# The last 256 tokens of a spiking transformer layer in five pieces instead of three

## The chip, the cores and the metric

One Trainium2 chip, 8 cores. Each core runs the same program on its own sequence of 2048 tokens, and no core waits for another. The metric is the device time of the slowest core, in microseconds (us).

## What is computed

One pre-norm transformer layer with a spiking feed-forward part, on `x` of 8 x 2048 x 1024:

```python
x = x + attention(layernorm(x))   # 8 heads of 128, softmax over blocks of 64
x = x + ffn(layernorm(x))

def ffn(x):
    h = square(relu(x @ W_fc.T))      # 1024 -> 4096
    y = h @ W_proj.T                  # 4096 -> 1024
    mem = 0
    for _ in range(5):                # reset = mem > 1
        mem = 0.9 * mem + y - reset   # spike = (mem > 1) after the update
    return (number of spikes) / 5
```

## The kernel before, in words

Attention works on four blocks of 512 tokens, the feed-forward part on four tiles `t` of 512 tokens. Each tile first has 32 groups of 8 matmuls "up" (`up_group`, L298), then the "down" product for its four token tiles `tt` of 128 tokens. Down of one `tt` is 64 matmuls of 512 columns (`down_step`, L367): 32 chunks `fc` of the inner dimension times two halves of the 1024 output columns. Each is preceded by a load of 128 x 128 weights, which here is the chunk of h. Products go to `ps_y[tt % 2]`, a PSUM tile of 1024 columns in f32 (two banks of 512 columns); up and attention use the three banks `ps_m[0..2]` of 512 columns in turn.

For token tiles 0 to 2 of the last tile, and all those before, the two halves alternate within one loop over `fc`, so that both become ready together and one `full_y` count tells VectorE (L407). Only for the very last (`t == 3 and tt == 3`, L396 to L401) does the whole of half 0 come before half 1, and each raises `full_y`.

VectorE (DVE) turns `y` into the number of spikes by five comparisons with constant levels: `spike_count` is one instruction of L585 (is_gt), four of L588 (is_gt and add, into `acc_sb` in bf16), and one of L593 (acc/5 + x, into `xr[tt]`), six in a row on the same columns, each waiting for the one before. `outputs(t, tt)` runs it on 1024 columns after waiting for `full_y` and for the residual rows `xr[tt]`; the last `tt` runs it as two halves of 512 columns (L662 to L666).

The order of the work is written out by hand on each of the five engines. PE goes on to token tile n only when `free_y` says that the counting of n - 2 has read its PSUM tile (`y_free`, L352 to L359). Stores of tiles 0 to 2 are issued from POOL (L676). The last tile's stores are issued from SP: three whole rows of 512 KB (L774), then two halves of 256 KB (L778), each waiting for `ve_out`; SP then waits until everything has landed (L781). ScalarE (ACT) and POOL have no work in the last 49 us, where only the down product of `t == 3` is left.

Of the kernel before, what the change touches and what calls it, by code (L numbers as in the profile page):

```python
# [69 lines left out]
def main_order():  # L70
    keys = []
    for b in range(-1, 4):
        keys += block_keys(b)
        if b >= 0:
            keys += [("o", b, tt, half) for tt in range(4) for half in range(2)]
    keys += [("up", 0, fc) for fc in range(EARLY_UP, 32)]
    for t in range(1, 4):
        keys += [("up", t, fc) for fc in range(32)]
    return {k: n for n, k in enumerate(keys)}


def ln_unit(b, s, first):


    if b <= 2 and s >= first and (s - first) % 4 == 0 and (s - first) // 4 < 4:
        return 4 * (b + 2) + (s - first) // 4
    return None


LN_STATS, LN_RSTD, LN_SCALE, LN_TURN = 2, 3, 4, 6  # L90
# [15 lines left out]
def build_nc():  # L106
# [11 lines left out]
    out_h = nc.dram_tensor("out", [T, D], F32, kind="ExternalOutput").ap()  # L118
# [8 lines left out]
    def at(name, offset, cols, dtype):  # L127
        return nc.alloc_sbuf_tensor_at(name, [128, cols], dtype, offset=base + offset)
# [21 lines left out]
    w2_sb = [at(f"w2_sb_{i}", a, 4096, BF16) for i, a in enumerate(w2_at)]  # L150
    xl = [at(f"xl_{i}", WORK + 65536 + 4096 * i, 1024, F32) for i in range(2)]
    xr = [at(f"xr_{i}", WORK + 73728 + 4096 * i, 1024, F32) for i in range(4)]
# [3 lines left out]
    acc_sb = at("acc_sb", WORK + 94208, 1024, BF16)  # L156
# [14 lines left out]
    ps_m = [e(nc.psum_tensor(f"ps_m{i}", [128, 512], F32)) for i in range(3)]  # L171
    ps_t = e(nc.psum_tensor("ps_t", [128, 1024], BF16))
    ps_y = [e(nc.psum_tensor(f"ps_y{i}", [128, 1024], F32)) for i in range(2)]
# [3 lines left out]
    def sem(name):  # L177
        return e(nc.semaphore(name))


    ld_xr = [sem(f"ld_xr{i}") for i in range(4)]
# [9 lines left out]
    st_last = sem("st_last")  # L191

    full_m = [sem(f"full_m{i}") for i in range(3)]
    free_m = [sem(f"free_m{i}") for i in range(3)]
# [3 lines left out]
    full_y, free_y = sem("full_y"), sem("free_y")  # L198
# [3 lines left out]
    ve_bqs, ve_eps, ve_out = sem("ve_bqs"), sem("ve_eps"), sem("ve_out")  # L202
# [3 lines left out]
    main_no = main_order()  # L206
# [8 lines left out]

    def emptied(key):
        return free_m[main_no[key] % 3], main_no[key] // 3 + 1

    def ln_source(i):

        if i < 4:
            return xr[i], (ld_xr[i], 16)
        return xl[i % 2], (ld_xl[i % 2], 16 * ((i - 4) // 2 + 1))
# [6 lines left out]
    def tensor_program(E):  # L230
# [127 lines left out]
            else:  # L358
                E.wait_ge(free_y, n - 1)  # L359

        def down_step(t, tt, fc, half):
            if tt == 0 and half == 0:
                E.wait_ge(ve_sq, 32 * t + fc + 1)
                if t == 0 and fc % 4 == 0:
                    E.wait_ge(ld_w2[fc // 4], 16)
            k0 = (fc % 4) * 1024 + half * 512
            return E.matmul(ps_y[tt % 2][:, half * 512:(half + 1) * 512],  # L367
                            h_sb[fc][:, tt * 128:(tt + 1) * 128],
                            w2_sb[fc // 4][:, k0:k0 + 512], start=(fc == 0), stop=(fc == 31))

        for i in range(4):
            turn_x(i)
# [17 lines left out]
        for t in range(4):  # L390
            if t > 0:
                for fc in range(32):
                    main(("up", t, fc))
            for tt in range(4):
                y_free(t, tt)
                if t == 3 and tt == 3:  # L396
                    for half in range(2):
                        for fc in range(32):
                            m = down_step(t, tt, fc, half)
                        m.then_inc(full_y, 1)  # L400
                    continue  # L401
                for fc in range(32):
                    if t < 3 and tt in (1, 2) and fc % 16 == 0:
                        turn_x(16 + 4 * (t + 1) + 2 * (tt - 1) + fc // 16)
                    for half in range(2):
                        m = down_step(t, tt, fc, half)
                m.then_inc(full_y, 1)  # L407


# [93 lines left out]
    def vector_program(E):  # L503
        steps = 0

        def chained(instruction):

            nonlocal steps
            steps += 1
            instruction.then_inc(ve_c, 1)  # L510
            return steps
# [68 lines left out]
        def spike_count(y, acc, x, before, last):  # L580


            if before > 0:
                E.wait_ge(ve_out, before)
            c = chained(E.tensor_single_scalar(acc, y, levels[0], ALU.is_gt))  # L585
            for level in levels[1:]:
                E.wait_ge(ve_c, c)
                m = E.scalar_tensor_tensor(acc, y, level, acc, ALU.is_gt, ALU.add)  # L588
                if level != levels[-1]:
                    c = chained(m)  # L590
            m.then_inc(free_y, 1)
            E.wait_ge(free_y, last)
            E.scalar_tensor_tensor(x, acc, 1.0 / NUM_STEPS, x, ALU.mult,  # L593
                                   ALU.add).then_inc(ve_out, 1)

        def outputs(t, tt):
            n = 4 * t + tt
            E.wait_ge(full_y, n + 1)
            E.wait_ge(ld_xr[tt], 16 * (5 + t))
            spike_count(ps_y[tt % 2][:], acc_sb[:], xr[tt][:], n, n + 1)  # L600
# [12 lines left out]
        for b in range(-1, 4):  # L613
            keys = block_keys(b)
            added = {}
            for s, key in enumerate(keys):
# [14 lines left out]
                if b >= 0 and s >= len(keys) - 4:  # L631
                    tt = s - (len(keys) - 4)
# [8 lines left out]
        for t in range(4):  # L641
            if t > 0:
                outputs(t - 1, 3)
                for fc in range(32):
                    square(t, fc)
            if t < 3:
                i = 20 + 4 * t
                ln_stats(i)
                ln_stats(i + 1)
                ln_scale(i)  # L650
                ln_scale(i + 1)
                ln_stats(i + 2)
                outputs(t, 0)
                ln_scale(i + 2)
                ln_stats(i + 3)
                ln_scale(i + 3)
            else:
                outputs(t, 0)
            outputs(t, 1)
            outputs(t, 2)  # L660

        E.wait_ge(ld_xr[3], 16 * 8)  # L662
        for half in range(2):
            hs = slice(half * 512, (half + 1) * 512)
            E.wait_ge(full_y, 16 + half)
            spike_count(ps_y[1][:, hs], acc_sb[:, hs], xr[3][:, hs], 15, 16 + half)  # L666


    def gpsimd_program(E):
# [53 lines left out]
    def sync_program(E):  # L723
        def rows(src, j):
            return src[j * 128:(j + 1) * 128, :]

        def xl_load(i):
            src = rows(x_h, i) if i < 16 else rows(x2_h, i - 16)
            if i >= 6:
                E.wait_ge(ve_xn, i - 1)  # L730
            if i >= 16:
                E.wait_ge(st_x2[i % 4], 16 * ((i - 16) // 4 + 1))
            E.dma_start(out=xl[i % 2][:], in_=src).then_inc(ld_xl[i % 2], 16)

        def xr_load(k, tt):

            src = rows(x_h, 4 * k + tt) if k < 4 else rows(x2_h, 4 * (k - 4) + tt)
            if 0 < k < 5:
                E.wait_ge(st_x2[tt], 16 * k)
            elif k > 4:  # L740
                E.wait_ge(st_out[tt], 16 * (k - 4))
            E.dma_start(out=xr[tt][:], in_=src).then_inc(ld_xr[tt], 16)

        for tt in range(4):
            xr_load(0, tt)
        E.wait_ge(ld_wk[0], 16)
        for i in range(4, 8):
            xl_load(i)
        E.dma_start(out=bo_sb[:], in_=bass.AP(bo_h.tensor, 0, [[0, 128], [1, 1024]])).then_inc(ld_bo, 16)
        xl_load(8)  # L750
        xl_load(9)

        for b in range(3):
            for i in (4 * b + 10, 4 * b + 11):
                xl_load(i)
            if b > 0:
                for tt in range(4):
                    xr_load(b, tt)
            for i in (4 * b + 12, 4 * b + 13):
                xl_load(i)  # L760
        for tt in range(4):
            xr_load(3, tt)
        for t in range(4):
            if 0 < t < 3:
                for i in (4 * t + 20, 4 * t + 21):
                    xl_load(i)
            for tt in range(4):
                xr_load(4 + t, tt)
            if t < 3:
                for i in (4 * t + 22, 4 * t + 23):  # L770
                    xl_load(i)
        for tt in range(3):
            E.wait_ge(ve_out, 13 + tt)
            E.dma_start(out=rows(out_h, 12 + tt), in_=xr[tt][:]).then_inc(st_last, 16)  # L774
        for half in range(2):
            hs = slice(half * 512, (half + 1) * 512)
            E.wait_ge(ve_out, 16 + half)
            E.dma_start(out=rows(out_h, 15)[:, hs], in_=xr[3][:, hs]).then_inc(st_last, 16)  # L778
        for tt in range(4):
            E.wait_ge(st_out[tt], 16 * 3)  # L780
        E.wait_ge(st_last, 16 * 5)  # L781

    with nc.Block() as block:
        @block.tensor
# [68 lines left out]
```

## Time and profile before

| | |
|---|---|
| three runs | 739.16, 741.18, 878.29 us; median 741.18 us |
| profiled execution | 740.5 us, span of its slowest core 739.0 us |
| spans of the 8 cores | 730.7 to 739.0 us |
| granted TensorE clock by core | 0.992 to 0.998 of full |
| PE busy | 709.6 us, 96% of the span |
| DVE busy | 368.7 us, 50% of the span |

The profiled execution's own time is 1.5 us above its span; the span runs from the first to the last instruction of the slowest core. Engines: PE is TensorE's matmuls, PEld its weight loads, DVE VectorE, ACT ScalarE, POOL GpSimd, SPq the queue of SyncE, from which these stores are issued. L367 is line 367 of the kernel. In a timeline a line gives start, duration, engine, source line, operation, output and input, and the count of merged instructions; brackets hold the idle time ahead and what ended it. PE's durations are 379 ns for each matmul of 512 columns, but they overlap; the rate is read from the starts.

### The profile page before, as it was taken

Reading aid. Unit: us, or ns where it says so; the run is one execution under the profiler, and the core shown is the slowest. Engines: PE = TensorE matmul, PEld = TensorE weight load, DVE = VectorE, ACT = ScalarE, POOL = GpSimd, SP = SyncE. Lnnn points to the kernel's source line nnn. Section 1 sums busy time; section 2 is a strip of 40 time slices with the busy share of each in tenths; the row PEclk is TensorE's granted clock in tenths of the full one; section 3 lists DMA queues with packets and bytes.
Section 4 is the critical chain, followed back from the end, with each engine's and each line's share of the span. In section 5 each row is a group of like instructions: output and inputs, shape, how many; then the busy total and the mean of one; then the engine's idle time right before and its main releaser. Section 6 shows DMA issues by size and latency. Waiting matters only on the chain.

```text
span 739.0 us, 10891 instructions; the slowest of 8 cores (730.7 to 739.0 us)
## 1 busy us (share of the span) xinstructions
PE 709.6 (96%) x3904; PEld 330.7 (45%) x3904; DVE 368.7 (50%) x632; ACT 195.9 (27%) x353; POOL 26.6 (4%) x53
## 2 busy tenths in 40 slices
PE   1979999999999999999999999999999999999996
PEld 1433454444445444444444444444444444444442
DVE  4222766565576556633656224556223656321357
ACT  3340561263056024312201332111332110332000
POOL 5000000000001000000000000000000000000000
PEclk9998999999999999999999999999999999999998
DMA  7999144257218999479321101221101121100001
GB/s 162 197 199 201 39 116 103 97 136 208 106 40 235 175 205 246 108 201 226 99 74 59 56 1 57 81 92 57 58 1 43 51 81 57 58 0 2 28 29 57
DMA packets 18771, 74.63 MB, mean 101 GB/s; under 512 B 2208, under 2 KB 2208, under 8 KB 16288
## 3 DMA queue, kind: packets, MB, share of 16 engines
q0 software_dynamic: 6768, 31.46, 22.3%
q1 hardware_dynamic: 9504, 34.08, 14.1%
q10 hardware_dynamic: 2448, 8.40, 2.9%
q8 instruction: 33, 0.54, 0.3%
q14 instruction: 18, 0.15, 0.1%
HBM read 82.33 MB, written 16.78 MB: 134 GB/s over the span
## 4 chain that ended last, share of the span: by engine, by line
PE 91%; DMA 6%; POOL 1%; DVE 1%; issue 0%; SPq 0%; DVEq 0%; POOLq 0%
PE ps_m L298 30%; PE ps_y L367 30%; PE ps_m L259 12%; PE ps_m L271 8%; PE ps_m L285 7%; DMA wv_sb<-Wv 5%; PE ps_t L241 2%; PE ps_y L320 1%; PE ps_y L348 1%; DMA xr<-x 1%; POOL wq_sb L671 1%; POOL wk_sb L671 1%; PE ps_t L332 0%; DVE acc_sb L588 0%; DVE acc_sb L585 0%
## 5 line engine op out<-in xcount | busy, mean ns | idle before, releaser
L298 PE MATMUL ps_m<-xn2t,w_sb 128*128 128x512 bf16 x1024 | 224.6, 379 | 0.0
L367 PE MATMUL ps_y<-w_sb,h_sb 128*128 128x512 bf16 x1024 | 223.6, 379 | 0.0
L367 PEld LDWEIGHTS ps_y<-w_sb,h_sb 128*128 128x128 bf16 x1024 | 99.7, 98 | 118.0
L298 PEld LDWEIGHTS ps_m<-xn2t,w_sb 128*128 128x128 bf16 x1024 | 98.9, 98 | 117.5
L440 ACT ACTIVATE h_sb<-ps_m 128x512 bf16<-128x512 f32 x128 | 76.5, 598 | 240.7 <-PE ps_m L298 240.7
L578 DVE TENSOR_TENSOR h_sb<-h_sb 128x512 bf16<-128x512 bf16 x128 | 53.4, 424 | 122.2 <-ACT h_sb L440 122.2
L588 DVE SCALAR_TENSOR_TENSOR acc_sb<-ps_y,acc_sb 128x1024 bf16<-128x1024 f32 (+1 forms) x68 | 79.0, 1162 | 7.1
L271 PE MATMUL ps_m<-wv_sb,xnt 128*128 128x512 bf16 x256 | 59.8, 390 | 5.7 <-DMA wv_sb<-Wv 5.7
L259 PE MATMUL ps_m<-xnt,wq_sb 128*128 128x512 bf16 x256 | 62.4, 388 | 1.4 <-ACT xnt L423 1.4
L259 PE MATMUL ps_m<-xnt,wk_sb 128*128 128x512 bf16 x256 | 60.8, 380 | 0.0
L585 DVE TENSOR_SCALAR acc_sb<-ps_y 128x1024 bf16<-128x1024 f32 (+1 forms) x17 | 19.8, 1163 | 82.0 <-PE ps_y L367 81.9
L285 PE MATMUL ps_m<-wo_sb,attn_sb 128*128 128x512 bf16 x256 | 55.9, 379 | 0.0
L433 ACT ACTIVATE q_sb<-ps_m,bqs_sb 128x512 bf16<-128x512 f32 x32 | 22.1, 689 | 88.5 <-PE ps_m L259 88.5
L271 PEld LDWEIGHTS ps_m<-wv_sb,xnt 128*128 128x128 bf16 x256 | 24.8, 100 | 35.8 <-issue 9.2
L285 PEld LDWEIGHTS ps_m<-wo_sb,attn_sb 128*128 128x128 bf16 x256 | 25.1, 98 | 30.2
L423 ACT COPY xn2t<-ps_t 128x1024 bf16<-128x1024 bf16 x16 | 16.2, 1012 | 79.4 <-PE ps_t L241 79.4
L573 DVE TENSOR_TENSOR xr<-ps_m,xr 128x512 f32<-128x512 f32 x32 | 22.1, 691 | 29.5 <-PE ps_m L285 29.5
L559 DVE CAST v_sb<-ps_m 128x512 bf16<-128x512 f32 x32 | 22.0, 689 | 28.1 <-PE ps_m L271 28.1
L241 PE MATMUL ps_t<-ident,xn 128*128 128x128 bf16 x256 | 21.1, 230 | 15.0 <-DVE xn L526 11.3
L259 PEld LDWEIGHTS ps_m<-xnt,wk_sb 128*128 128x128 bf16 x256 | 23.5, 98 | 26.6 <-issue 0.8
L259 PEld LDWEIGHTS ps_m<-xnt,wq_sb 128*128 128x128 bf16 x256 | 23.2, 99 | 27.1 <-issue 3.3
L516 DVE BATCH_NORM_STATS2 stat<-xl 128x6 f32<-128x512 f32 x28 | 19.2, 685 | 28.7 <-DMA xl<-x 28.7
(43 smaller groups left out, 347.9 us busy)
## 6 DMA issues: line engine op xcount, KB each, us to landing
xr<-x SPq DMA_DIRECT2D x32, 512.0 KB, 6.4
xl<-x SPq DMA_DIRECT2D x28, 512.0 KB, 4.8
w_sb<-Wfc POOLq DMA_DIRECT2D x8, 1024.0 KB, 11.8
x<-xr ACTq DMA_DIRECT2D x16, 512.0 KB, 3.2
w_sb<-Wpr POOLq DMA_DIRECT2D x8, 1024.0 KB, 29.6
out<-xr POOLq DMA_DIRECT2D x12, 512.0 KB, 2.9
wq_sb<-Wq POOLq DMA_DIRECT2D x8, 256.0 KB, 17.4
wk_sb<-Wk POOLq DMA_DIRECT2D x8, 256.0 KB, 19.0
```

The source lines that it names most:

```text
L241: m = E.transpose(ps_t[:, c * 128:(c + 1) * 128], xn[i % 2][:, c * 128:(c + 1) * 128], ident[:])
L259: m = E.matmul(bank(key)[:], w_sb[:, k0:k0 + 128], xnt[p % 2][:, c * 512:(c + 1) * 512], start=(c == 0), stop=(c == 7))
L271: m = E.matmul(bank(key)[:], xnt[p % 2][:, c * 512 + tt * 128:c * 512 + (tt + 1) * 128], wv_sb[:, k0:k0 + 512], start=(c == 0), stop=(c == 7))
L285: m = E.matmul(bank(key)[:], attn_sb[:, h * 512 + tt * 128:h * 512 + (tt + 1) * 128], wo_sb[:, k0:k0 + 512], start=(h == 0), stop=(h == 7))
L298: m = E.matmul(bank(key)[:], w1_sb[fc // 4][:, k0:k0 + 128], xn2t[t % 2][:, c * 512:(c + 1) * 512], start=(c == 0), stop=(c == 7))
L367: return E.matmul(ps_y[tt % 2][:, half * 512:(half + 1) * 512], h_sb[fc][:, tt * 128:(tt + 1) * 128], w2_sb[fc // 4][:, k0:k0 + 512], star ...
L433: m = E.activation(q_sb[:, h * 512:(h + 1) * 512], bank(key)[:], ACT.Identity, bias=bqs_sb[:, h:h + 1], scale=DKS)
L440: m = E.activation(h_sb[key[2]][:], bank(key)[:], ACT.Relu)
L559: E.tensor_copy(v_sb[:, v0:v0 + 512], bank(key)[:]).then_inc(emptied(key)[0], 1)
L573: E.tensor_tensor(xr[tt][:, hs], bank(key)[:], xr[tt][:, hs], ALU.add).then_inc(emptied(key)[0], 1)
L578: E.tensor_tensor(h_sb[fc][:], h_sb[fc][:], h_sb[fc][:], ALU.mult).then_inc(ve_sq, 1)
L588: m = E.scalar_tensor_tensor(acc, y, level, acc, ALU.is_gt, ALU.add)
```

## The change

Token tile 2 of the last tile gets the treatment that token tile 3 had, and both are cut by a list `LAST` of (tile, first column, columns): two pieces of 512 for tile 2, and 512, 256 and 256 for tile 3. Each piece has its own 32 matmuls, over all `fc`, its own `full_y` count, its own six VectorE instructions and its own store. The number of matmul columns is the same; the last 512 columns take 64 matmuls of 256 columns in place of 32 of 512. The very last piece is written to the bank `ps_m[0]` instead of the bank of the piece before it, after a wait for that bank's last reader.

```diff
+LAST = [(2, 0, 512), (2, 512, 512), (3, 0, 512), (3, 512, 256), (3, 768, 256)]
...
+    def last_bank(piece):
+        tt, first, n = piece
+        return ps_m[0][:, 0:n] if piece == LAST[-1] else ps_y[tt % 2][:, first:first + n]
...
-        def down_step(t, tt, fc, half):
-            if tt == 0 and half == 0:
+        def down_step(out, t, tt, fc, first, n):
+            if tt == 0 and first == 0:
                 E.wait_ge(ve_sq, 32 * t + fc + 1)
                 if t == 0 and fc % 4 == 0:
                     E.wait_ge(ld_w2[fc // 4], 16)
-            k0 = (fc % 4) * 1024 + half * 512
-            return E.matmul(ps_y[tt % 2][:, half * 512:(half + 1) * 512],
+            k0 = (fc % 4) * 1024 + first
+            return E.matmul(out,
                             h_sb[fc][:, tt * 128:(tt + 1) * 128],
-                            w2_sb[fc // 4][:, k0:k0 + 512], start=(fc == 0), stop=(fc == 31))
+                            w2_sb[fc // 4][:, k0:k0 + n], start=(fc == 0), stop=(fc == 31))
...
                 y_free(t, tt)
-                if t == 3 and tt == 3:
-                    for half in range(2):
+                if t == 3 and tt >= 2:
+                    for piece in (piece for piece in LAST if piece[0] == tt):
+                        if piece == LAST[-1]:
+                            E.wait_ge(free_m[0], sum(n % 3 == 0 for n in main_no.values()))
                         for fc in range(32):
-                            m = down_step(t, tt, fc, half)
+                            m = down_step(last_bank(piece), t, tt, fc, *piece[1:])
                         m.then_inc(full_y, 1)
                     continue
...
-            outputs(t, 2)
-
-        E.wait_ge(ld_xr[3], 16 * 8)
-        for half in range(2):
-            hs = slice(half * 512, (half + 1) * 512)
-            E.wait_ge(full_y, 16 + half)
-            spike_count(ps_y[1][:, hs], acc_sb[:, hs], xr[3][:, hs], 15, 16 + half)
+            if t < 3:
+                outputs(t, 2)
+
+        for n, (tt, first, cols) in enumerate(LAST):
+            cs = slice(first, first + cols)
+            E.wait_ge(full_y, 15 + n)
+            E.wait_ge(ld_xr[tt], 16 * 8)
+            spike_count(last_bank((tt, first, cols)), acc_sb[:, cs], xr[tt][:, cs],
+                        max(14, 13 + n if n < 4 else 16), 15 + n)
...
-        for tt in range(3):
+        for tt in range(2):
             E.wait_ge(ve_out, 13 + tt)
             E.dma_start(out=rows(out_h, 12 + tt), in_=xr[tt][:]).then_inc(st_last, 16)
-        for half in range(2):
-            hs = slice(half * 512, (half + 1) * 512)
-            E.wait_ge(ve_out, 16 + half)
-            E.dma_start(out=rows(out_h, 15)[:, hs], in_=xr[3][:, hs]).then_inc(st_last, 16)
+        for n, (tt, first, cols) in enumerate(LAST):
+            cs = slice(first, first + cols)
+            E.wait_ge(ve_out, 15 + n)
+            E.dma_start(out=rows(out_h, 12 + tt)[:, cs], in_=xr[tt][:, cs]).then_inc(st_last, 16)
...
-        E.wait_ge(st_last, 16 * 5)
+        E.wait_ge(st_last, 16 * 7)
```

## Rows read from the trace of the kernel before

**Rows 1.** The page's head and its busy times by engine
```profile
span 739.0 us, 10891 instructions; the slowest of 8 cores (730.7 to 739.0 us)
...
PE 709.6 (96%) x3904; PEld 330.7 (45%) x3904; DVE 368.7 (50%) x632; ACT 195.9 (27%) x353; POOL 26.6 (4%) x53
```
**Rows 2.** Chain that ended last, from 690 us: start, duration, what
```profile
689.83 41.89 PE ps_y L367 x194
731.72 0.03 issue
...
731.88 0.70 DVE acc_sb L585
...
735.86 0.69 DVE xr L593
```
**Rows 3.** Timeline of the slowest core, 700 to 741 us: DVE and the stores
```profile
704.33 1.23 DVE L585 TENSOR_SCALAR acc_sb<-ps_y 128x1024 bf16<-128x1024 f32 x1 [5.94 <-PE ps_y L367]
...
710.97 1.23 DVE L593 SCALAR_TENSOR_TENSOR xr<-acc_sb,xr 128x1024 f32<-128x1024 bf16 x1
...
718.14 1.23 DVE L585 TENSOR_SCALAR acc_sb<-ps_y 128x1024 bf16<-128x1024 f32 x1 [5.94 <-PE ps_y L367]
...
724.78 1.23 DVE L593 SCALAR_TENSOR_TENSOR xr<-acc_sb,xr 128x1024 f32<-128x1024 bf16 x1
...
726.12 0.69 DVE L585 TENSOR_SCALAR acc_sb<-ps_y 128x512 bf16<-128x512 f32 x1
726.91 3.08 DVE L588 SCALAR_TENSOR_TENSOR acc_sb<-ps_y,acc_sb 128x512 bf16<-128x512 f32 x4
730.10 0.69 DVE L593 SCALAR_TENSOR_TENSOR xr<-acc_sb,xr 128x512 f32<-128x512 bf16 x1
730.86 6.10 SPq L778 DMA_DIRECT2D out<-xr  x2
731.88 0.69 DVE L585 TENSOR_SCALAR acc_sb<-ps_y 128x512 bf16<-128x512 f32 x1 [1.09 <-PE ps_y L367]
732.68 3.08 DVE L588 SCALAR_TENSOR_TENSOR acc_sb<-ps_y,acc_sb 128x512 bf16<-128x512 f32 x4
735.86 0.69 DVE L593 SCALAR_TENSOR_TENSOR xr<-acc_sb,xr 128x512 f32<-128x512 bf16 x1
```
**Rows 4.** The stores' queue on SP, 690 to 741 us: total wait, times, longest
```profile
SPq L777 <- DVE xr L593: 9.8, 2, 5.4
SPq L781 <- DMA out<-xr: 1.5, 1, 1.5
SPq L783 <- PEq L783: 0.2, 1, 0.2
```
**Rows 5.** PE's timeline, 577.5 to 593 us: matmuls of 128 and 512 columns
```profile
577.81 0.61 PE L241 MATMUL ps_t<-ident,xn 128*128 128x128 bf16 x8
578.26 7.07 PE L367 MATMUL ps_y<-w_sb,h_sb 128*128 128x512 bf16 x32
585.16 0.61 PE L241 MATMUL ps_t<-ident,xn 128*128 128x128 bf16 x8
```
**Rows 6.** Weight loads of those 128-column matmuls over the run: min/median/max
```profile
L241 PEld LDWEIGHTS ps_t<-ident,xn x256: 97/98/147, 11.3 to 600.2; 128*128 128x128 bf16 x128
```
**Rows 7.** Busy time by engine in a stretch of the end, with the granted clock
```profile
core 7: us, PE busy (x) PEld busy (x) DVE busy (x) ACT busy (x) POOL busy (x), PEclk, DMA share, GB/s
...
718.00:725.00 7.00, 7.00 (x34) 3.18 (x33) 6.34 (x6) 0.00 (x0) 0.00 (x0) 1.00 0.00 0
```
**Rows 8.** DVE's groups by shape: busy us, mean ns of one, idle before
```profile
L547 DVE TENSOR_TENSOR p_sb<-e_sb,rsum 128x256 bf16<-128x256 f32 x32 | 13.6, 426 | 3.3
L535 DVE TENSOR_TENSOR e_sb<-ps_y,nmax 128x256 f32<-128x256 f32 x32 | 13.6, 425 | 3.3
...
L553 DVE COPY pt_sb<-ps_t 128x256 bf16<-128x256 bf16 x32 | 9.0, 281 | 5.0 <-PE ps_t L332 4.6
...
L588 DVE SCALAR_TENSOR_TENSOR acc_sb<-ps_y,acc_sb 128x512 bf16<-128x512 f32 x8 | 5.5, 692 | 0.8
```
**Rows 9.** DMA issues from SP: KB each, median us from issue to landing
```profile
out<-xr SPq DMA_DIRECT2D x3, 512.0 KB, 2.6
...
out<-xr SPq DMA_DIRECT2D x2, 256.0 KB, 2.0
```

More of the change, by code:

```diff
@@ L405, in tensor_program @@
                     for half in range(2):
-                        m = down_step(t, tt, fc, half)
+                        m = down_step(ps_y[tt % 2][:, half * 512:(half + 1) * 512],
+                                      t, tt, fc, half * 512, 512)
                 m.then_inc(full_y, 1)
```

## The prediction

> **What bounds the kernel now.** I read the page's head first: PE is busy for 709.6 us of 739.0, DVE for half of it [rows 1]. The change leaves the matmul columns as they are, so only what lies behind the last matmul is open. The chain that ended last says what that is: from 689.83 us PE alone, up to 731.72, then only the six DVE instructions of the last half, the last of which starts at 735.86 and ends at 736.55 [rows 2, 3]. The timeline of the last 40 us gives the beats [rows 3]:
> - Token tile 2 is ready at 718.14, where DVE starts on its 1024 columns. The stretch from 704.33 to 718.14 is 13.81 us for 64 matmuls: 216 ns each.
> - DVE counts tile 2 until 726.01 (724.78 + 1.23) and starts the first half of tile 3 at 726.12. That half was ready at about 725.0, so it waited 1.1 us for DVE.
> - It ends at 730.79. The second half is ready at 731.88 (DVE waits 1.09 us for PE), and ends at 736.55: 4.67 us for six instructions of 512 columns.
> - SP issues the last store of 256 KB at 736.63 (the merged row starts at 730.86 and ends at 736.96, and an issue takes 0.33). Landing takes 2.0 us [rows 9], so 738.63, and 0.37 us of closing waits lead to the span's end at 739.0. Of that landing SP's own view shows 1.5 us as waiting [rows 4].
>
> So the tail behind PE is 4.67 us of counting, 0.08 to the issue, 2.0 to land and 0.37 to close: 7.1 us in 739, about 1%. The change can take something from the first and third terms, and nothing else.
>
> **The change part by part.** Call the pieces A (tile 2, columns 0 to 511), B (the rest of tile 2), C (tile 3, first half), D and E (256 columns each).
>
> *PE.* A, B and C are 32 matmuls of 512 columns each. Only their order changes for A and B; the last tile of before already ran half by half and took 731.88 - 718.14 = 13.74 us for 64, no more than 13.81 for the alternating order [rows 3]. So B is ready at 718.14, A half a tile earlier, about 711.3, and C at 718.14 + 13.74/2 = 725.01. D and E are 64 matmuls of 256 columns, which this kernel has nowhere. I bound them by the nearest shapes at a granted clock of 1.00, the 2.4 GHz level [rows 7]: 8 of 128 columns take 578.26 - 577.81 = 0.45 us, 56 ns each, and 32 of 512 take 585.16 - 578.26 = 6.90 us, 216 ns each [rows 5]. The line between them is 56.3 + 128 x (215.6 - 56.3)/384 = 109.4 ns at 256 columns; I take it, since both ends lie on one line with an offset of only 3 ns. D is then ready at 725.01 + 3.50 = 728.51 and E at 732.01, against 731.88: 0.13 us later for the same columns. The new wait ahead of E is for the last read of ps_m[0], an up product of more than 50 us before; what is queued behind it are E's 32 matmuls, and it costs nothing.
>
> At this place the Trainium skill speaks against the change. What the rows show: weight loads of 98 ns each [rows 6] belong to matmuls that start every 56 ns [rows 5], so the loads overlap each other's matmuls at a stretch shorter than D's and E's. The Trainium skill, TensorE: Matmul & The Clock Gate (section The mechanism, of its Part 3 on packing), says that a weight load overlaps matmuls in flight only when their row groups differ; here all use the whole array. By that rule each of the 64 would take load plus matmul. The trace disagrees so far, but only with transposes; I keep it as a rival, priced from rows below.
>
> *DVE.* Six instructions on 1024 columns become twelve on 512; six on 512 become twelve on 256. The first: A is ready at 711.3, but DVE is busy with tile 1 until 712.20 (710.97 + 1.23) [rows 3]. A starts at 712.31 with the 0.11 us between two countings (726.01 to 726.12) and ends at 716.98, before B is ready: it is hidden, with 1.16 us to spare. B runs from 718.14 to 722.81, where before the whole of tile 2 ran to 726.01. DVE now waits for C: 725.01 to 729.68, 1.1 us sooner than before. An instruction of 256 columns isn't in this form before; the nearest are a two-input one that reads PSUM in f32, 425 ns, one that writes bf16 from f32, 426 ns, and they fit the forms that are there (512 columns 692, 1024 columns 1225: 1.04 ns a column, so 426 at 256) [rows 3, 8]. From 512 columns the start-to-start distance is 0.80 (731.88 to 732.68), 0.10 above the duration. A piece of 256 is 6 x 0.426 + 5 x 0.10 = 3.06 us. Ends for the range: 281 ns each, a bf16 copy of 256 columns (2.19 us a piece), and 692 ns each, as for 512 columns (4.65) [rows 8].
>
> Now the chain: C ends 729.68. D was ready at 728.51, so it starts at 729.79 and ends at 732.85. E was ready at 732.01, so it starts at 732.96 and ends at **736.02**. Before it was 736.55: 0.53 us are saved, not the 1.6 that the shorter last piece alone suggests (4.67 - 3.06), because behind C the limit is no longer PE: DVE is 0.95 us behind when E is ready. DVE's last row of work from C on is one chain without a gap.
>
> *Stores.* There are seven on SP in place of five, at 0.33 us of issue each, on a queue that is otherwise idle (9.8 us of waits for two stores) [rows 3, 4]. The stores of A to D land while DVE counts on: 256 KB took 2.0 us, and D's is issued 3.2 us ahead of E's. The last has 128 KB, in rows of 1 KB. 512 KB took 2.6 and 256 KB 2.0 [rows 9]; by bytes alone 128 KB would be 1.7, and at worst as long as 512 KB, 2.6. Below, two sizes allow nothing under 1.4, the offset of their line. I take 1.75, near the line but not on it, as the rows in DRAM are half as long: 0.25 us less. The Trainium skill, Perfetto Trace Analysis (section DMA Optimizations), warns that small DMAs, under 2 KB, carry a significant overhead per transfer; by that the last store would gain nothing. No row here has 1 KB stores.
>
> *Sum.* -0.53 - 0.25 = -0.8 us on the span: 738.2. The profiled execution is 740.5, so 740.5 - 0.8 = **739.7 us**. The median of the runs shown is 741.18, and the lowest 739.16: 740.5 lies between them, and the saving is smaller than their distance. All cores have the same tail, so the slowest stays the slowest.
>
> **The rivals.**
> 1. *The last store gains nothing* (rows of 1 KB eat what fewer bytes give). For it: an offset of 1.4 us already outweighs the bytes. Against: the step of 0.6 us from 512 to 256 KB. Only the 0.53 remains: 740.0. At the worst end (2.6 us) it is 740.6, no gain at all.
> 2. *PE pays for 64 short matmuls* (the side of slower). Place: D and E. If load and matmul go one after the other, a step costs 98 + 109 = 207 ns; if each costs as much as one of 512 columns, 216. E is then ready at 725.01 + 64 x 0.207 = 738.26 or at 738.83, and PE is the last to be ready: the end of counting is 741.32 or 741.89, 4.8 to 5.3 us later than before. Less 0.25 for the store: 745.0 to 745.6. It decides from the point where 725.01 + 64 s + 3.06 exceeds 736.55 + 0.25, at s = 136 ns a matmul; up to 124 ns it costs nothing, as DVE is behind anyway. Against it: the 56 ns at 128 columns [rows 5, 6]. For it: these are transposes, and no plain product of 256 columns is in the trace.
> 3. *DVE's short instructions differ from 426 ns.* At 692 ns, D and E take 4.65 us each: 729.79 + 4.65 + 0.11 + 4.65 = 739.20, 2.65 later than before, less 0.25: 742.9. At 281 ns, D ends at 731.98, E starts at 732.09 and ends at 734.28: 2.27 sooner, with the store 738.0. Against both: four forms on one line [rows 3, 8].
> 4. *The tail does as worked out, but the rest of the run differs by more.* The first 730 us are untouched, but the cores' spans differ by 8.3 us [rows 1] and the two lower runs by 2.0. Then the measured time can be anywhere from 738 to 742.5 with the same tail; read by itself it would show nothing.
>
> **How the numbers follow.** Forecast 0.60 (739.7, its own range 739.2 to 740.2, if runs repeat); rival 1 0.12; rival 2 0.06; rival 3 0.06 (half each way); rival 4 0.16. For the range I leave out rival 2 and the outer part of rival 4, and take in both ends of rival 3: 737.8 to 742.9. Two per cent is 14.8 us, about what a measurement of this kernel can tell from no change; the whole tail behind PE is 7.1 us, and the worst rival costs 5. So faster by over 2%: 0.01, within: 0.98, slower: 0.01, the ends for something that no row here shows.
>
> **What would show it.** Right: DVE's timeline from C on has no idle time; D's instructions are near 426 ns; E starts about 1 us after PE's last matmul, and the pieces of 256 take 3.1 us each; DVE waits some 2.2 us between B and C (722.81 to 725.01); the last store lands in 1.7 to 1.8 us; PE's last 64 starts are 109 ns apart. Wrong: DVE's E waits for PE (then rival 2, seen in the starts of D's matmuls), instructions of 256 columns above 0.5 us, a landing of 2.0 us or more. If the tail behind C's ready mark (725.01 to the end, 14.0 us before) isn't 0.5 to 1.1 us shorter, the working is wrong whatever the total says.

## Result: 0.23% faster, twice what was forecast, and below the range

The changed kernel takes 736.29 us (median of 14 runs, 735.35 to 864.1), the kernel before 738.81 us (median of 14, 736.35 to 878.29, among them the three runs shown above). The ratio is 0.9977, with a 95% interval of 0.9966 to 0.9988: 1.7 us saved. It leaves out the two slow executions, at 864 us (where four of the cores had a granted clock of 0.84) and at 878 us. The two medians are 2.5 us apart, more than the 1.7 of the ratio; I go by the ratio. A second set gave 0.9974 [0.9959, 0.9989]. Forecast were 739.7 us, thus 0.8 us less than 740.5, a ratio of 0.9989.

The profiled execution took 736.52 us, its slowest core 735.0. Here is the timeline of DVE and the stores on that core, from token tile 1 of the last tile on (it answers to [rows 3]):

```profile
701.20 1.23 DVE L597 TENSOR_SCALAR acc_sb<-ps_y 128x1024 bf16<-128x1024 f32 x1 [5.94 <-PE ps_y L376]
...
709.17 0.69 DVE L597 TENSOR_SCALAR acc_sb<-ps_y 128x512 bf16<-128x512 f32 x1
...
713.15 0.69 DVE L605 SCALAR_TENSOR_TENSOR xr<-acc_sb,xr 128x512 f32<-128x512 bf16 x1
713.92 19.39 SPq L792 DMA_DIRECT2D out<-xr  x5
715.01 0.69 DVE L597 TENSOR_SCALAR acc_sb<-ps_y 128x512 bf16<-128x512 f32 x1 [1.16 <-PE ps_y L376]
...
718.99 0.69 DVE L605 SCALAR_TENSOR_TENSOR xr<-acc_sb,xr 128x512 f32<-128x512 bf16 x1
721.91 0.69 DVE L597 TENSOR_SCALAR acc_sb<-ps_y 128x512 bf16<-128x512 f32 x1 [2.23 <-PE ps_y L376]
...
725.89 0.69 DVE L605 SCALAR_TENSOR_TENSOR xr<-acc_sb,xr 128x512 f32<-128x512 bf16 x1
726.50 0.42 DVE L597 TENSOR_SCALAR acc_sb<-ps_y 128x256 bf16<-128x256 f32 x1
727.02 2.01 DVE L600 SCALAR_TENSOR_TENSOR acc_sb<-ps_y,acc_sb 128x256 bf16<-128x256 f32 x4
729.14 0.42 DVE L605 SCALAR_TENSOR_TENSOR xr<-acc_sb,xr 128x256 f32<-128x256 bf16 x1
729.48 0.42 DVE L597 TENSOR_SCALAR acc_sb<-ps_m 128x256 bf16<-128x256 f32 x1
730.01 0.42 DVE L600 SCALAR_TENSOR_TENSOR acc_sb<-ps_m,acc_sb 128x256 bf16<-128x256 f32 x1
730.89 1.48 DVE L600 SCALAR_TENSOR_TENSOR acc_sb<-ps_m,acc_sb 128x256 bf16<-128x256 f32 x3 [0.46 <-DVE acc_sb L600]
732.48 0.42 DVE L605 SCALAR_TENSOR_TENSOR xr<-acc_sb,xr 128x256 f32<-128x256 bf16 x1
```

Piece A starts at 709.17, B at 715.01, C at 721.91, D at 726.50, E at 729.48, and DVE ends at 732.90. Measured from B's start (the mark at which tile 2 is ready, 718.14 before), DVE ends after 17.89 us, before after 736.55 - 718.14 = 18.41. The span ends 19.99 us after the mark, before 20.86: on this core the tail is 0.87 us shorter, to within 0.1, as spans are given to 0.1 us. I call that stretch, from the mark to the span's end, the tail, and all that is ahead of it the front. Averaged over the 8 cores of each profile the tails are 20.00 and 20.79 us: 0.79 less.

PE's timeline and the stores of the same core, the latter with KB each and median us to landing (they answer to [rows 5, 9]):

```profile
725.00 3.66 PE L376 MATMUL ps_m<-w_sb,h_sb 128*128 128x256 bf16 x32
```
```profile
out<-xr SPq DMA_DIRECT2D x3, 256.0 KB, 2.0
out<-xr SPq DMA_DIRECT2D x2, 128.0 KB, 1.7
```

The 32 matmuls of E fill 3.66 us with one matmul's 272 ns at their end, so 31 starts lie (3.66 - 0.27)/31 = 109 ns apart. The last store lands in 1.7 us, 0.3 sooner than one of 256 KB.

**The front.** The slowest core's span fell by 4.0 us between the two profiles, of which the tail is 0.87. The rest is there long before the place of the change. PE's first matmul of q, DVE's first addition of the output projection, and the count of tile 1 in the last tile, in the kernel before (core 7):

```profile
20.43 1.86 PE L259 MATMUL ps_m<-xnt,wq_sb 128*128 128x512 bf16 x4 [1.35 <-ACT xnt L423]
```
```profile
125.23 0.68 DVE L573 TENSOR_TENSOR xr<-ps_m,xr 128x512 f32<-128x512 f32 x1
```

and in the changed kernel (core 2):

```profile
20.88 1.44 PE L268 MATMUL ps_m<-xnt,wq_sb 128*128 128x512 bf16 x3 [1.35 <-ACT xnt L435]
```
```profile
122.10 0.68 DVE L585 TENSOR_TENSOR xr<-ps_m,xr 128x512 f32<-128x512 f32 x1
```

From that addition to the count of tile 1 it is 704.33 - 125.23 = 579.10 us before and 701.20 - 122.10 = 579.10 after: the same to 10 ns. PE's first matmul of q is even 0.45 us later in the changed kernel, so the whole difference of these two fronts, 3.13 us, arises between 21 and 125 us. (Four other cores of the changed kernel's profile lost some 0.9 us behind that point; in the repeat b_again all eight took 579.1.) What PE waited for there, in the changed kernel's waits (total us, times, longest):

```profile
PE ps_t L250 <- DVE xn L538: 11.7, 1, 11.7
PE ps_t L250 <- ACT xnt L435: 3.7, 3, 1.2
PE ps_m L280 <- DMA wv_sb<-Wv: 3.4, 1, 3.4
```

Before, the wait for the weights Wv was 2.3 us longer, as this row of its waits shows:

```profile
PE ps_m L271 <- DMA wv_sb<-Wv: 5.7, 1, 5.7
```

The cores of one execution differ in the same way. In the kernel before, core 6 has no wait for Wv and makes that first addition at 116.96, core 7 waits 5.7 us and makes it at 125.23. It isn't the only such wait: core 4 of b_again makes it at 124.8 without any wait for Wv, after 17.7 us of waits for DVE's xn, where core 6 has 10.0.

On one core the difference could be chance. Whether it is was the second question of the experiments.

### The profile page after: what moved, and what is told of

The parts are those of the page before. It is cut to its first block, busy times and chain, and to the rows that moved or that the text cites. A ratio compares the mean times of both kernels' runs of the same rounds, so it can differ in the third digit from the quotient of the medians.

```text
span 735.0 us, 10914 instructions; the slowest of 8 cores (730.5 to 735.0 us)
## 1 busy us (share of the span) xinstructions
PE 702.7 (96%) x3861; PEld 333.6 (45%) x3936; DVE 370.6 (50%) x644; ACT 195.4 (27%) x353; POOL 26.7 (4%) x53
## 4 chain that ended last, share of the span: by engine, by line
PE 89%; DMA 6%; DVE 2%; issue 1%; POOL 1%; ACT 0%; DVEq 0%; SPq 0%; ACTq 0%; POOLq 0%
PE ps_m L307 30%; PE ps_y L376 29%; PE ps_m L268 11%; PE ps_m L280 8%; PE ps_m L294 7%; DMA wv_sb<-Wv 5%; PE ps_t L250 2%; DMA xr<-x 1%; PE ps_y L329 1%; PE ps_y L357 1%; DVE acc_sb L600 1%; POOL wq_sb L685 1%; POOL wk_sb L685 1%; PE ps_t L341 0%; DVE acc_sb L597 0%
## 5 line engine op out<-in xcount | busy, mean ns | idle before, releaser
L376 PE MATMUL ps_y<-w_sb,h_sb 128*128 128x512 bf16 (+1 forms) x1003 | 218.8, 376 | 1.1
L600 DVE SCALAR_TENSOR_TENSOR acc_sb<-ps_y,acc_sb 128x1024 bf16<-128x1024 f32 (+2 forms) x72 | 78.6, 1092 | 7.5
L268 PE MATMUL ps_m<-xnt,wq_sb 128*128 128x512 bf16 x248 | 60.6, 386 | 2.4 <-ACT xnt L435 1.4
L280 PE MATMUL ps_m<-wv_sb,xnt 128*128 128x512 bf16 x251 | 58.1, 386 | 3.9 <-DMA wv_sb<-Wv 3.4
L268 PE MATMUL ps_m<-xnt,wk_sb 128*128 128x512 bf16 x246 | 59.1, 380 | 1.2 <-issue 1.0
L597 DVE TENSOR_SCALAR acc_sb<-ps_y 128x1024 bf16<-128x1024 f32 (+2 forms) x18 | 19.6, 1091 | 78.8 <-PE ps_y L376 78.7
L538 DVE TENSOR_SCALAR xn<-xl,mv,rstd 128x1024 bf16<-128x1024 f32 x28 | 22.7, 812 | 19.9 <-ACT rstd L430 18.9
```

Source lines behind the costliest of these rows:

```text
L268: m = E.matmul(bank(key)[:], w_sb[:, k0:k0 + 128], xnt[p % 2][:, c * 512:(c + 1) * 512], start=(c == 0), stop=(c == 7))
L280: m = E.matmul(bank(key)[:], xnt[p % 2][:, c * 512 + tt * 128:c * 512 + (tt + 1) * 128], wv_sb[:, k0:k0 + 512], start=(c == 0), stop=(c == 7))
L376: return E.matmul(out, h_sb[fc][:, tt * 128:(tt + 1) * 128], w2_sb[fc // 4][:, k0:k0 + n], start=(fc == 0), stop=(fc == 31))
L538: E.tensor_scalar(xn[i % 2][:], src[:], mv[i % 2][:, 0:1], rstd[i % 2][:, 0:1], ALU.subtract, ALU.mult).then_inc(ve_xn, 1)
```

## Experiments

Each kernel ran with the kernel before on one chip; ratios are to that, with 95% intervals. Every execution also lists the span of each core, and tails are means over the 8 cores of a profile. From both I split each kernel's gain: the mean span of the 8 cores, less that of the kernel before, is the change of the tail plus that of the front. What stands behind +- is a standard error.

**a_same**, the kernel before against itself, no edit.

> The kernel before, once more, against itself. Tail theory (the change acts only behind the ready mark of token tile 2, and takes 0.87 us there): ratio 1.000, the tail from the start of tile 2's counting to the span's end again 20.9 us on every core; the slowest core and its wait for the Wv weights will differ from the profile shown. Rival (the front of the run is drawn anew each time and that explains what the change moved beyond 0.9 us): the same ratio, but medians of two sets of runs of one program that lie up to 1 us apart, and PE's wait for Wv on the slowest core anywhere between 0 and 6 us.

Ratio 1.0005 [0.9988, 1.0022], tail 20.82 us, and the mean over cores is the same to 0.01 us. Two sets of one program agree within their error: half the ratio's interval is 1.3 us, and the mean over cores has a standard error of 0.13.

**b_again**, the changed kernel once more.

> The changed kernel once more. Tail theory: ratio 0.9988 (0.87 us of 738), tail on every core 20.0 us, with a gap of 0.46 us inside the last piece on all of them. Rival (the changed program also shifts the front, by 0.8 us and more): ratio 0.9977 or less again, and the start of piece B's counting averaged over cores 0.8 us or more sooner than the start of tile 2's counting in a_same.

Ratio 0.9974, tail 19.98. The mean of the cores is 732.26 us against 733.97 of before, 1.70 +- 0.10 less: 0.81 from the tail and 0.9 from the front. The tail is as the tail theory has it, and the gap of 0.46 us is there on all cores; that the tail is all is refuted. The rival's other sign isn't there: in the two profiles B's mark is only 0.2 us sooner than that of a_same (712.52 against 712.75, means over cores), not 0.8. One execution can't decide it: the mean over cores varies from one execution of a_same to the next by 0.38 us (standard deviation). The front's 0.9 rests on twelve executions against 32.

**c_tile2**, the first part alone:

```diff
-LAST = [(2, 0, 512), (2, 512, 512), (3, 0, 512), (3, 512, 256), (3, 768, 256)]
+LAST = [(2, 0, 512), (2, 512, 512), (3, 0, 512), (3, 512, 512)]
...
-        E.wait_ge(st_last, 16 * 7)
+        E.wait_ge(st_last, 16 * 6)
```

> The first part alone: tiles 2 and 3 in four pieces of 512, the last 512 columns uncut. Tail theory: C ends 1.1 us sooner, but the last piece waits for PE as before: ready 13.74 after B's mark, counting 4.67, store of 256 KB in 2.0. The tail stays 20.9 us and the ratio 1.000. Rival (splitting tile 2 itself brings the gain): tail 20.0 to 20.4, ratio 0.9990.

Ratio 0.9992 [0.9976, 1.0007], tail 20.85 us. In its timeline (core 4) the last piece waits for PE:

```profile
725.19 0.69 DVE L597 TENSOR_SCALAR acc_sb<-ps_y 128x512 bf16<-128x512 f32 x1 [2.23 <-PE ps_y L376]
...
732.10 0.69 DVE L597 TENSOR_SCALAR acc_sb<-ps_m 128x512 bf16<-128x512 f32 x1 [2.23 <-PE ps_m L376]
```

DVE has 2.23 us to spare ahead of each, where before it was late at C. Splitting tile 2 alone gains nothing.

**d_quarters**, the second part alone:

```diff
-LAST = [(2, 0, 512), (2, 512, 512), (3, 0, 512), (3, 512, 256), (3, 768, 256)]
+LAST = [(3, 0, 512), (3, 512, 256), (3, 768, 256)]
...
-                if t == 3 and tt >= 2:
+                if t == 3 and tt == 3:
...
```

> The second part alone: tile 2 whole, tile 3 in 512, 256 and 256. Tail theory: DVE is late throughout. From tile 2's mark: its count ends at 7.87, C runs 7.98 to 12.65, D to 15.7 and E to 18.7, against 18.41 before; with a last store 0.3 us shorter the tail is 20.7 to 20.9 us, ratio 1.000; if the last piece also has the 0.4 us gap, 21.1. Rival (the shorter last piece brings its 1.6 us by itself): tail 19.0 to 19.3, ratio 0.998.

Tail 20.73 us, as expected: only 0.06 below before. On its slowest core (tile 2's mark at 714.12) DVE never rests from C on:

```profile
722.10 0.69 DVE L597 TENSOR_SCALAR acc_sb<-ps_y 128x512 bf16<-128x512 f32 x1
...
726.68 0.42 DVE L597 TENSOR_SCALAR acc_sb<-ps_y 128x256 bf16<-128x256 f32 x1
...
729.67 0.42 DVE L597 TENSOR_SCALAR acc_sb<-ps_m 128x256 bf16<-128x256 f32 x1
```

So neither part gives more than 0.06 us, and both together 0.79: tile 2 in halves makes DVE free for C, and the short last piece turns that into time. Yet the ratio is 0.9979 [0.9966, 0.9992], since the front fell by 0.9 us here too. By time alone one would have credited the quarters with the gain.

**e_one_store**, D and E stored together behind E.

```diff
         for n, (tt, first, cols) in enumerate(LAST):
+            if n == 3:
+                continue
+            if n == 4:
+                first, cols = 512, 512
             cs = slice(first, first + cols)
             E.wait_ge(ve_out, 15 + n)
...
```

> The changed kernel, but D and E stored together after E: 256 KB in place of 128 KB at the end. Theory (the short store lands 0.3 us sooner): landing 2.0 us, tail 20.3 us instead of 20.0. Rival (the end of the span has some other fixed cost and the store's size does not matter): tail 20.0.

Tail 20.31 against 19.98 to 20.00; the ratio is 0.9989 [0.9972, 1.0006]. The store's size is worth 0.3 us.

**f_wait_prev**: each piece first waits for the piece before it.

```diff
-                        max(14, 13 + n if n < 4 else 16), 15 + n)
+                        14 + n, 15 + n)
```

> The changed kernel, but each piece's counting first waits for the result of the piece right before it (the changed kernel lets D and E start while the piece before is still writing). Theory: between C and D and between D and E the start-to-start distance grows from 0.61 and 0.34 us to 0.80 and 0.53, the tail from 20.0 to 20.4 us. Rival (the distance is set by the engine, not by the wait): no difference.

Tail 20.41, 0.4 more than the changed kernel's; ratio 0.9978 [0.9964, 0.9992]. On its slowest core (5) C's last instruction, D's first, D's last and E's first start at

```profile
726.81 0.69 DVE L605 SCALAR_TENSOR_TENSOR xr<-acc_sb,xr 128x512 f32<-128x512 bf16 x1
727.61 0.42 DVE L597 TENSOR_SCALAR acc_sb<-ps_y 128x256 bf16<-128x256 f32 x1
...
730.25 0.42 DVE L605 SCALAR_TENSOR_TENSOR xr<-acc_sb,xr 128x256 f32<-128x256 bf16 x1
730.79 0.42 DVE L597 TENSOR_SCALAR acc_sb<-ps_m 128x256 bf16<-128x256 f32 x1
```

0.80 and 0.54 us apart, against 0.61 (725.89 to 726.50) and 0.34 (729.14 to 729.48) in the changed kernel. The looser wait, a detail of the diff, saves 0.19 and 0.20 us at the two places.

**g_uneven**: tile 3 in 448, 320 and 256 columns, D and E in two banks of ps_m.

```diff
-LAST = [(2, 0, 512), (2, 512, 512), (3, 0, 512), (3, 512, 256), (3, 768, 256)]
+LAST = [(2, 0, 512), (2, 512, 512), (3, 0, 448), (3, 448, 320), (3, 768, 256)]
...
```

> The changed kernel with tile 3 cut into 448, 320 and 256 columns, the last two in ps_m. Theory (behind C the changed kernel is bound by DVE, 1 us late): C is ready at 6.05 after B's mark and counted by 10.3, D ready at 10.4 and counted by 13.9, E ready at 13.9 and counted by 17.0, against 17.9 in the changed kernel (with its gap); tail 19.1 to 19.3 us with no gap, 19.5 with one; ratio to before 0.9976 or 0.7 us below the changed kernel. Rival (the last piece's length alone sets the end): no difference to the changed kernel, 20.0.

Tail 19.41 us, 0.6 below the changed kernel, on the 19.5 expected with the gap. C starts 6.05 us after B's mark. The ratio is 0.9967 [0.9951, 0.9983], the lowest of all kernels here, though its interval overlaps the changed kernel's; its mean over cores is 2.00 +- 0.12 us below before, the changed kernel's 1.70 +- 0.10. The bound behind C was DVE.

**h_shift**: four tiny instructions on DVE ahead of A.

```diff
+        for _ in range(4):
+            E.wait_ge(ve_c, chained(E.memset(rsum[:], 0.0)))
```

> The changed kernel with four added tiny memsets of an unused tile on DVE ahead of piece A, which has 1.1 us to spare. They cost under 0.8 us there and nothing behind. Theory (the 0.46 us gap inside the last piece is a place in DVE's instruction stream, where the next instructions have to be fetched): the gap comes the same number of instructions after the start of the program, that is four instructions sooner, two or three places into piece D's end or E's start, and the tail stays 20.0. Rival (the gap belongs to the instruction or the PSUM bank, with PE just finished): it stays between the second and third instruction of the last piece.

Tail 19.99; ratio 0.9973 [0.9955, 0.999]. The gap moved, on all 8 cores (core 5 is shown):

```profile
725.81 2.01 DVE L600 SCALAR_TENSOR_TENSOR acc_sb<-ps_y,acc_sb 128x256 bf16<-128x256 f32 x4
728.29 0.43 DVE L605 SCALAR_TENSOR_TENSOR xr<-acc_sb,xr 128x256 f32<-128x256 bf16 x1 [0.47 <-DVE acc_sb L600]
728.64 0.42 DVE L597 TENSOR_SCALAR acc_sb<-ps_m 128x256 bf16<-128x256 f32 x1
729.16 2.01 DVE L600 SCALAR_TENSOR_TENSOR acc_sb<-ps_m,acc_sb 128x256 bf16<-128x256 f32 x4
```

It stood ahead of E's third instruction, and stands now ahead of D's sixth. These are three instructions, but eight steps of DVE's program with the waits between them, and eight is what four memsets with a wait each add. The traces record the waits too. Counted with them, the gap is in front of DVE's 1340th record on every core of the changed kernel and of the seven other runs whose program is that long. So it belongs to a place in DVE's program, not to an operation or a bank. And the place is a regular one. Where a wait is fulfilled and the engine idle, the next instruction follows 0.05 us behind the wait; it follows only after 0.39 to 0.43 us at the records 188, 316, 1084, 1212 and 1340, on all cores of all runs, the kernel before included, and nowhere else. All five lie whole multiples of 128 apart. The kernel before ends with its 1319th record; the change makes the program 29 records longer and so brings such a place into its tail. That the fetch of the next instructions causes it fits, but isn't shown.

**Where the front comes from.** Next came kernels that leave the tail alone. **i_pe_cut** is the kernel before with only the last half's matmuls cut, one count and one store; **j_pad** is the kernel before with 32 small matmuls, whose result nobody reads, behind the last real one; **k_after_pad** is the same added to the changed kernel. The edit of the last two:

```diff
+        def pad(n):
+            E.wait_ge(free_m[1], sum(k % 3 == 1 for k in main_no.values()))
+            for i in range(n):
+                E.matmul(ps_m[1][:, 0:64], h_sb[i % 32][:, 0:128], w2_sb[0][:, 0:64],
+                         start=True, stop=True)
...
+        pad(32)
```

> The kernel before; only the last 512 columns' matmuls are 64 of 256 columns in place of 32 of 512, still with one count, one counting of 512 columns and one store. Over all undisturbed runs so far, the kernels with matmuls of 256 columns have a mean span of the 8 cores that is 0.7 us shorter than their tail explains, those without have not (before 734.0, a_same 734.0, c_tile2 734.0; d_quarters 733.0 with a tail only 0.1 us shorter). Theory 1 (the longer program of PE, 64 instructions more, is what goes with a sooner start of the steady part, ahead of 120 us): mean of the 8 cores 733.3 with a tail of 20.9 to 21.0 us, so that the mean over cores falls by 0.6 to 0.7 without any gain behind. Theory 2 (it comes from the further counting pieces and stores): mean 734.0 to 734.1, as before.

> The kernel before with 32 matmuls of 64 columns (64 PE instructions with their weight loads) added behind the last one, into a bank that nobody reads: they run beside the last counting. Tail 20.9 us in either theory. Theory 1 (the number of PE instructions, thus the size of the program, moves the front): mean of the 8 cores 733.3 against 734.0. Rival (the matmuls of 256 columns or the pieces do it): 734.0.

> The changed kernel with the same 64 PE instructions added behind its last matmul. Tail 20.0 us in either theory. If the front's gain grows or falls with the program's size, the mean of the 8 cores leaves the changed kernel's 732.3 to 732.5 by 0.5 us or more; if the size only has to pass a point, or has nothing to do with it, it stays.

i_pe_cut: 1.0003 [0.9981, 1.0026], with a tail of 20.89. j_pad: **0.9977** [0.9962, 0.9992] with a tail of 20.80, no shorter than before. Useless matmuls at the end give the same ratio as the change. k_after_pad: 0.9971 [0.9956, 0.9986], tail 19.98. So pieces and counts aren't needed for the front's gain; and the number of instructions alone, theory 1, fails at i_pe_cut, which has 64 more.

Was there a point just behind 64? **l_pad0** and **m_pad16** are `pad(0)` (only the wait) and `pad(16)` on the kernel before, **n_cut_pad2** is `pad(2)` on i_pe_cut, and **p_sp_waits** puts 65 fulfilled waits on SP:

```diff
+        for _ in range(65):
+            E.wait_ge(st_out[0], 16)
         E.wait_ge(st_last, 16 * 5)
```

> The kernel before with one added PE instruction at its end, a wait that is long fulfilled. Tail 20.8 us. Where the front's gain goes with passing a point in the size of PE's program (64 more instructions in i_pe_cut did nothing, 65 in j_pad and 65 to 67 in the cut kernels gave 0.7 us): mean of the 8 cores as before, within 0.2 us. If any change of the program's layout redraws it: it may differ by 0.5 us.

> The kernel before with 33 added PE instructions (16 matmuls of 64 columns, their loads and a wait), half of j_pad. Tail 20.8 us. By a point near 64: mean of the 8 cores as before, within 0.2 us. By a gain that grows with size: 0.3 us less than before. By a gain from whatever the added matmuls do after the last one: 0.7 less, as j_pad.

> i_pe_cut (which showed no gain at the front) with two more matmuls and a wait at PE's end, 69 added instructions in all. Tail 20.9 to 21.0 us. By a point near 64 instructions: mean of the 8 cores 0.7 us below before. Rival (i_pe_cut lacks something else that j_pad and the cut kernels have): as before, within 0.2 us.

> The kernel before with 65 added instructions on SP, all waits long fulfilled, ahead of its last wait: they run while the last store is on its way or before it, so the tail may grow by 0 to 2 us (65 waits at some 0.02 to 0.05 us each), which the trace will show apart. Front, by the size of the whole program: mean of the 8 cores 0.7 us less than the tail explains. By the size of PE's program alone: as before.

Ratios: 1.0006 [0.999, 1.0022], 1.0025 [1.001, 1.0039], 0.9989 [0.9976, 1.0002] and 1.004 [1.0024, 1.0055]. p_sp_waits' loss is its tail, 22.95 us, 2.2 more than before. The waits take longer than that, since part of them runs while the last store lands. The stores' issues on its slowest core (6):

```profile
728.49 6.09 SPq L778 DMA_DIRECT2D out<-xr  x2
```

They end at 734.58, and the span at 738.7: 4.1 us, where before it was 739.0 - 736.96 = 2.0. Of those 2.0, SP waited 1.5 us for the landing [rows 4], and its waits have no such row here. So the 65 waits fill 2.2 + 1.5 = 3.7 us, some 56 ns each. n_cut_pad2 went the way that the point near 64 asks for, by 0.5 us instead of 0.7; m_pad16 went against it, and against every one of its three forecasts. Last, repeats on another chip, and **r_after_pad16**, `pad(16)` on the changed kernel:

> j_pad once more, to see whether the front belongs to the program. If it does: mean of the 8 cores again 0.7 us below the kernel before of the same chip. If it belongs to the chip or the hour: anything within 0.5 us of it.

> m_pad16 once more. If the front belongs to the program: mean of the 8 cores again 0.5 us above the kernel before. If to the chip or the hour: anything within 0.5 us of it, not in that direction again.

> The changed kernel with 33 PE instructions added at its end. Its tail stays 20.0 us. If the 33 instructions of m_pad16 cost 0.5 us at the front whatever else the program holds: mean of the 8 cores 0.5 above the changed kernel, thus 0.9 to 1.0 below before. If only a point near 64 added instructions counts: 1.4 to 1.5 below before, as the changed kernel.

Ratios 0.9988 [0.9971, 1.0004], 1.0006 [0.9989, 1.0023], 0.9977 [0.9958, 0.9996]. All splits together, in us against the kernel before; the standard error of a mean over cores is 0.08 to 0.17, that of a tail under 0.05:

```
kernel          PE instr. added   mean of 8 cores   tail    front
a_same                  0             +0.01        +0.03   -0.02
c_tile2                 1             -0.01        +0.06   -0.07
p_sp_waits              0             +2.31        +2.16   +0.15
l_pad0                  1             +0.20         0.00   +0.20
m_pad16, m_again       33         +0.53, +0.32     +0.02   +0.51, +0.30
i_pe_cut               64             +0.13        +0.10   +0.03
j_pad, j_again         65         -0.67, -0.43     +0.01   -0.68, -0.44
b_again (the change)   65             -1.70        -0.81   -0.89
d_quarters             65             -0.94        -0.06   -0.88
e_one_store            65             -1.04        -0.48   -0.56
f_wait_prev            65             -1.03        -0.38   -0.65
h_shift                65             -1.61        -0.80   -0.81
g_uneven               66             -2.00        -1.38   -0.62
n_cut_pad2             69             -0.40        +0.09   -0.49
r_after_pad16          98             -1.21        -0.74   -0.47
k_after_pad           130             -1.46        -0.81   -0.65
```

(A matmul counts twice, with its weight load; a wait once.) The front goes with the program: the kernels built on the change have the gain on all three chips that they ran on, and both repeats kept their sign on another chip, though smaller, -0.44 for -0.68 and +0.30 for +0.51. (Each repeat alone is weak: j_again's 0.43 lies within the 0.5 us that was granted to chance beforehand, and both ratios have 1 in their interval.) It isn't made by what the change does to the tail: j_pad and d_quarters have it with a tail as before. All ten kernels with 65 or more added instructions on PE have it, none with 64 or fewer, a pattern seen first in these same runs; but 33 cost 0.3 to 0.5, so it is no plain function of size. r_after_pad16 decides nothing: its 1.21 lies between the 0.9 to 1.0 and the 1.4 to 1.5 of its two theories. What property of the program counts, and how it makes the first 120 us shorter, stays open.

## Why the prediction was wrong, step by step

- **The bound and the size of the tail: right.** Tail 0.79 us shorter on average, forecast 0.78 (0.53 and 0.25).
- **PE: right.** C is ready 6.90 us behind B (6.87), and a matmul of 256 columns takes 109 ns (109.4). Rival 2 falls. By the Trainium skill's rule in TensorE: Matmul & The Clock Gate (section The mechanism), that a weight load overlaps matmuls in flight only in other row groups, each would have cost 207 ns by the prediction's estimate; with 98 ns loads over the whole array and starts 109 ns apart the trace disagrees, now for products too. The same section also has loads into the background weight buffer pulled ahead of matmuls in flight, and with that the trace agrees.
- **DVE's short instructions: right**, 0.42 us; rival 3 falls. A is hidden, DVE waits 2.23 us between B and C (2.2).
- **The chain C, D, E: right in sum, by two misses that cancel.** D "starts at 729.79", 0.11 us behind C's end, took the spacing of before, where C waits for the result before it. The diff's `before` argument lets D and E start while the piece ahead is still writing: 0.19 us less twice, shown by f_wait_prev. Against that, the gap of 0.46 instead of 0.10 in E costs 0.36, and it breaks the sign "DVE's timeline from C on has no idle time". That the two cancel, and the sum came out to 0.01 us, is luck.
- **The last store: right in direction**, 1.7 us for 1.75, and e_one_store shows 0.3. Rival 1 falls, and by what the Trainium skill's Perfetto Trace Analysis (section DMA Optimizations) says of small DMAs, as the prediction read it, it would have been 2.0; a store of 128 KB in rows of 1 KB took 1.7.
- **The step that failed** is rival 4's "The first 730 us are untouched". Untouched in the code, but the mean front moved by 0.6 to 0.9 us, and j_pad shows that this needs no change of any useful work. It doubles the saving. The sum has no term for it. Rival 4 looked at the right place, the rest of the run, but took what happens there for chance between runs, with a chance of 0.16; the runs show a shift that goes with the program. What causes it stays open. The other part of the miss is the level: the forecast stood on one execution of 740.5 and three runs with a median of 741.18; fourteen runs give 738.81. With the right tail and that level it would have been 738.0, inside the range and 1.7 us above 736.29. The front's 0.9 is half of that; the other half is that the medians of these fourteen and fourteen runs lie 2.5 us apart, where the ratio has 1.7.

## What to carry to other kernels

When the end of a kernel is a producer and a consumer in pieces, write down both clocks: a shorter last piece pays only where the consumer has caught up, and the consumer's lead pays only where the last piece is short; here each half alone changed the tail by no more than 0.06 us, and both together by 0.8. Cut so that each piece is ready just when the one before is done (448, 320, 256 took another 0.6 us from the tail). And with effects under 0.3%, compare the stretch that was changed in the traces, and try an edit that does nothing: a pad of useless instructions moved the ratio to 0.9977 in one set of runs and 0.9988 in another, the change to 0.9977 and 0.9974.

## What was not expected of the hardware

- A program that does the same work for its first 700 us ends them 0.4 to 0.7 us sooner in the mean over cores with 32 useless matmuls added at its end, and 0.3 to 0.5 later with 16; in the profiles the steady part, from the first addition of the output projection at 117 to 126 us to the count of tile 1, keeps its length of 579.1 us on every core but four of the changed kernel's first profile.
- DVE stops for 0.36 us more than usual in front of the same record of its program, on all cores, whatever the instruction there, and at four earlier places, multiples of 128 records ahead of it, in the kernel before too.
- Without a wait for the result before, a DVE instruction starts 0.08 us before the one ahead of it has ended (725.89 + 0.69 = 726.58 against 726.50).
- 65 fulfilled waits on SP take 3.7 us, some 56 ns each; 1.5 us of them run beside the landing of the last store.
